# The scan's multiplier and addend pairs kept in PSUM instead of SBUF in a gated recurrence

### Which function is being tuned?

```python
def step(h, z_t):
    gate = jax.nn.sigmoid(h @ Wh.T + z_t @ Wz.T + b)
    h_new = jnp.tanh(h * leak + gate * z_t)
    return (h_new, h_new)
_, hs = jax.lax.scan(step, h_t, jnp.swapaxes(z, 0, 1))
...
x = x + _L0_cond_ref(x, cond_1024, ...)      # this is z
x = x + _L1_cond_ref(cond_1024, x, ...)      # out = z + hs
```

### What was edited?

`gl` is no longer a tensor in SBUF: the pairs of half c lie in columns 64 to 127 of the PSUM bank whose columns 0 to 63 hold the scan's result of that half. ScalarE's tanh of the gate and VectorE's addition write there, and the scan reads there and writes its result into the same bank. ScalarE's tanh of the gate has one more wait: for the addition into the same bank (`leaked`), which belongs to the same step and half.

```diff
--- before.py
+++ after.py
@@ -54,7 +54,9 @@
         pre_gate = [[bank(f"pre_gate{p}{m}") for m in range(C)] for p in range(2)]
         mlp = [bank(f"mlp{m}") for m in range(C)]
         pre_bank = [bank(f"pre{c}") for c in range(C)]
-        pre = [pre_bank[c][:, 0:2 * B].rearrange("p (b j) -> p b j", j=2) for c in range(C)]
+
+        pre, gl = ([pre_bank[c][:, i * 2 * B:(i + 1) * 2 * B].rearrange("p (b j) -> p b j", j=2) for c in range(C)]
+                   for i in range(2))
 
 
         ident = sb("ident", [P, P])
@@ -113,7 +115,6 @@
         yT = sb("yT", [P, C, TOK])
 
 
-        gl = sb("gl", [P, C, B, 2])
         h_hi = sb("h_hi", [P, C, B], F16)
         h_lo = sb("h_lo", [P, C, B], F16)
 
@@ -569,8 +570,9 @@
 
             def gate_tanh(n, s):
                 for c in range(C):
+                    act.wait_ge(leaked, 2 * (TB * n + s) + c + 1)
                     act.wait_ge(gate_in, 2 * (TB * n + s) + c + 1)
-                    act.activation(gl[:, c, :, 0], pre_gate[n % 2][c][:, s * B:(s + 1) * B],
+                    act.activation(gl[c][:, :, 0], pre_gate[n % 2][c][:, s * B:(s + 1) * B],
                                    ACT.Tanh, scale=gate_scale).then_inc(gate_out, 1)
 
             def state_tanh(n, s):
@@ -696,7 +698,7 @@
 
             def leak_h(c, state, n, s):
 
-                dve.scalar_tensor_tensor(gl[:, c, :, 1], state, leak_col[:, c:c + 1],
+                dve.scalar_tensor_tensor(gl[c][:, :, 1], state, leak_col[:, c:c + 1],
                                          zp[:, n % 2, c, s, :, 1], ALU.mult, ALU.add).then_inc(leaked, 1)
 
             def scan(n, s):
@@ -707,7 +709,7 @@
 
                     dve.tensor_tensor_scan(pre[c].rearrange("p b j -> p (b j)"),
                                            zp[:, n % 2, c, s, :, :].rearrange("p b j -> p (b j)"),
-                                           gl[:, c, :, :].rearrange("p b j -> p (b j)"),
+                                           gl[c].rearrange("p b j -> p (b j)"),
                                            0.0, ALU.mult, ALU.add).then_inc(pre_made, 1)
 
             def rest_of_h(n, s):
```

### Where does the old version spend its time?

How to read it: one execution, slowest core, us unless ns; L and a number is a source line. 1 busy time by engine, 2 the same in 40 slices (tenths; PEclk the granted TensorE clock), 3 DMA queues, 4 the chain that set the end, 5 groups by cost and what they waited for, 6 DMA issues and landing times.

```text
span 465.8 us, 13396 instructions
## 1 busy us (share of the span) xinstructions
PE 426.9 (92%) x4485; PEld 288.1 (62%) x4501; DVE 376.7 (81%) x1840; ACT 261.3 (56%) x1728; POOL 28.8 (6%) x40
## 2 busy tenths in 40 slices
PE   6888999999999999999999999999999999996643
PEld 5344766667676767666666767676666667674532
DVE  4236688988888888888888888888888888888676
ACT  2010466665656566666656565666666565656443
POOL 3000000001010101010000101010101001010000
PEclk9999999999999999999999999999999999998655
DMA  8950123125353533414152535244241535150201
GB/s 299 421 213 1 46 75 64 59 81 91 93 91 93 91 93 61 116 33 92 68 92 92 92 92 91 93 66 116 35 85 68 92 91 92 49 90 2 47 1 46
DMA packets 11307, 42.12 MB, mean 90 GB/s; under 512 B 1475, under 2 KB 2150, under 8 KB 10214
## 3 DMA queue, kind: packets, MB, share of 16 engines
q0 software_dynamic: 4032, 14.68, 19.2%
q1 hardware_dynamic: 7200, 26.58, 16.6%
q10 hardware_dynamic: 6, 0.00, 0.0%
HBM read 18.19 MB, written 23.07 MB: 89 GB/s over the span
## 4 chain that ended last, share of the span: by engine, by line
PE 75%; DVE 15%; ACT 5%; issue 5%; POOL 0%; DVEq 0%; POOLq 0%; ACTq 0%
PE pre_gate L429 14%; PE pre_gate L423 13%; PE mlp L324 12%; PE mlp L290 12%; PE pre_gate L290 11%; PE mlp L265 7%; DVE pre L708 6%; ACT gl L573 4%; DVE v_sb L660 3%; DVE h_lo L717 2%; PE pre_gate L457 2%; DVE u_sb L660 1%; DVE zp L667 1%; ACT h_hi L580 1%; PE mlp L438 1%
## 5 line engine op out<-in xcount | busy, mean ns | idle before, releaser
L708 DVE TENSOR_TENSOR_SCAN pre<-zp,gl 128x64 f32<-128x64 f32 x512 | 123.9, 287 | 49.2 <-ACT gl L573 48.7
L423 PEld LDWEIGHTS pre_gate<-h_hi,wh_part 128*128 128x128 f16 x2040 | 80.7, 97 | 96.5 <-ACT h_hi L580 90.4
L580 ACT ACTIVATE h_hi<-pre 128x32 f16<-128x32 f32 x512 | 97.4, 198 | 60.9 <-DVE pre L708 60.2
L573 ACT ACTIVATE gl<-pre_gate 128x32 f32<-128x32 f32 x512 | 74.0, 197 | 95.5 <-PE pre_gate L429 90.5
L423 PE MATMUL pre_gate<-h_hi,wh_part 128*128 128x32 f16 x2040 | 107.2, 180 | 19.0 <-ACT h_hi L580 18.0
L699 DVE SCALAR_TENSOR_TENSOR gl<-h_all,leak_col,zp 128x32 f32<-128x32 f32 x510 | 104.2, 246 | 0.0
L581 ACT ACTIVATE h_all<-pre 128x32 f32<-128x32 f32 x512 | 95.7, 191 | 0.0
L429 PE MATMUL pre_gate<-h_lo,wh_part 128*128 128x32 f16 x1020 | 85.1, 183 | 5.5 <-DVE h_lo L717 2.9
L717 DVE TENSOR_TENSOR h_lo<-h_all,h_hi 128x32 f16<-128x32 f32 x512 | 80.5, 186 | 6.6 <-ACT h_all L581 5.7
L429 PEld LDWEIGHTS pre_gate<-h_lo,wh_part 128*128 128x128 f16 x1020 | 56.2, 98 | 17.2 <-DVE h_lo L717 9.9
L290 PE MATMUL mlp<-xT,down 128*128 128x512 f32 x120 | 65.6, 632 | 0.0
(11 more groups left out here) (118 smaller groups left out, 420.6 us busy)
## 6 DMA issues: line engine op xcount, KB each, us to landing
w<-in_W SPq DMA_DIRECT2D x8, 1024.0 KB, 13.9
xT<-in_x SPq DMA_DIRECT2D x16, 512.0 KB, 4.3
out<-z_hi SPq DMA_DIRECT2D x14, 512.0 KB, 5.0
out<-z_lo POOLq DMA_DIRECT2D x14, 512.0 KB, 8.3
out<-h_all POOLq DMA_DIRECT2D x14, 512.0 KB, 5.3
wT<-in_Wt SPq DMA_DIRECT2D x1, 512.0 KB, 12.9
out<-yT SPq DMA_DIRECT2D x1, 512.0 KB, 2.7
w<-in_w SPq DMA_DIRECT2D x1, 256.0 KB, 2.9
```

The lines of the kernel that those rows point to most:

```text
L423: pe.matmul(pre_gate[n % 2][m][:, s * B:(s + 1) * B], wh_part[:, w, k, m * P:(m + 1) * P], h_hi[:, k, :], start=False, stop=False, skip_gr ...
L573: act.activation(gl[:, c, :, 0], pre_gate[n % 2][c][:, s * B:(s + 1) * B], ACT.Tanh, scale=gate_scale).then_inc(gate_out, 1)
L580: act.activation(h_hi[:, c, :], pre[c][:, :, 1], ACT.Tanh, scale=0.5).then_inc(hi_made, 1)
L708: dve.tensor_tensor_scan(pre[c].rearrange("p b j -> p (b j)"), zp[:, n % 2, c, s, :, :].rearrange("p b j -> p (b j)"), gl[:, c, :, :].rear ...
```

### What were the times without the change?

| | before |
|---|---|
| median of 3 runs | 467.02 us |
| the profiled execution's own time | 467.52 us |
| its span in the trace | 465.8 us |
| TensorE busy (matmuls) | 426.9 us, 92% |
| VectorE busy | 376.7 us, 81% |
| ScalarE busy | 261.3 us, 56% |
| one scan, mean (512 of them) | 287 ns |
| one tanh of the gate, mean (512) | 197 ns |
| one addition in `leak_h`, mean (510) | 246 ns |

### What was predicted before the run?

It took the loop and TensorE's filling as close to balance, the chain of waits being mostly TensorE. 95 tanh x 40 ns gain 3.8 us, less a little TensorE takes back: 463.6 us, range 458.5 to 475.

### Faster or slower?

Slower: a run takes 1.4% more time than it did.

| | before | after |
|---|---|---|
| median of 4 runs each | 467.26 us | 474.9 us |
| lowest and highest | 466.3, 471.95 us | 474.23, 476.57 us |
| profiled execution, span | 467.52, 465.8 us | 476.57, 474.8 us |
| the first half's scan starts: first step, last step | 52.6, 462.1 us | 54.0, 471.2 us |
| the 255 steps between (the loop) | 409.5 us | 417.2 us |

The ratio is 1.0141, with a 95% interval of 1.0081 to 1.0201: the change made the kernel slower by 1.4%. The loop alone is 7.7 us longer. The last two rows of the table are read from the single records of the scans.

A forecast was written before the change was run, and what follows sets the result against it.

The forecast's parts named there:

- the new wait as a dependence: Gate's tanh must wait for the addition; the second tanh may lose some tens of ns, but the second scan queues anyway.
- ScalarE's gain in PSUM: The gate's tanh (197 ns), writing PSUM instead of SBUF, gains 0 to 50 ns, estimated at 40 ns.
- VectorE's part: The scan, reading its pairs from PSUM, stays at 287 ns; the addition's write into PSUM may get dearer.
- Its strongest way to a slower kernel: Scan takes turns reading and writing one PSUM bank: 63 ns per scan, up to 489 us; chance of slower 0.28.
- The number of steps that pay: The gate's tanh has 4% of the chain, 18.6 us or some 95 tanh, each gaining 40 ns.

### Why the kernel became slower, and the prediction wrong

**The main cause.** The kernel became slower, 474.9 against 467.26 us, because the gate's tanh got a second wait, written ahead of the one that matters. With two waits, the trace has a semaphore instruction of its own on ScalarE before each tanh, and its record names its semaphore: as the change has it, the one that the gate's matmul raises, and with the two lines exchanged the one that the addition raises (alone in 498 of the 512 tanh; the first tanh of a block can have further waits). So the wait written last becomes the separate instruction. As the change has it, that instruction begins some 36 ns after the matmul's end, and the tanh starts 72 ns after it: 108 ns from matmul to tanh, against 37 ns before. This lies in the recurrence's loop and is paid in nearly every one of the 256 steps. With that wait alone, and the pairs left in SBUF, the kernel took 486.03 us; with a wait in its place that had been met before the first step, it took 485.82 us; with the wait for the addition written behind the one for the matmul, 467.88 us, as before the change. The changed kernel with just these two lines exchanged took 458.75 us. So the price is the position of the wait, not the dependence and not PSUM.

**The sum as measured.** From the first step's scan to the last step's, the wait in front of the other costs 16.2 us (425.7 against 409.5 us, with the pairs in SBUF and the wait that was met before the first step). The pairs in PSUM gain 8.5 us (409.5 against 401.0 us, with the waits in the better order). The difference, 7.7 us, is what the change made of the loop (409.5 to 417.2 us). The two parts add up, because the same loop sets the pace of nearly every step. The 8.5 us have two sources: 4.8 us lie in steps most of which became 26 ns shorter (18 ns the first tanh, 4 ns the first scan), and 3.7 us in the second and the fifth step of the blocks, where VectorE's side work begins earlier beside the second scan; why it does was not tested.

**The step of the prediction that failed.** It looked at the new wait as a dependence: when do the additions end, and does the tanh then have to wait? It answered that the second tanh might start some tens of ns later and that the second scan queues behind the first anyway. That answer holds: with the waits in the better order the second tanh starts 153 ns after the first instead of 94, and the step is still shorter than before, 1516 against 1542 ns. What it put at nothing is the wait itself: it takes time on ScalarE, 71 ns between the matmul and the first tanh (108 against 37 ns), though the addition it waits for ended some 180 ns before (the first addition ends 1190 ns after the step's first scan starts, the first tanh starts at 1373 ns).

**ScalarE's gain in PSUM was taken too large.** The prediction had 40 ns for each tanh, by analogy with ScalarE's reads (387 against 437 ns). It was 18 ns (the first tanh of a step went from 200 to 182 ns in the middle blocks). The analogy was weak from the start: the 387 ns are a Gelu, the 437 ns a copy that reads every second element, so those two rows differ in more than the memory. The Trainium skill (Perfetto Trace Analysis, Optimizing Scalar/DVE Operations) gives about 93 ns of access overhead for ScalarE on SBUF and 51 ns on PSUM; the trace agrees in the direction, with less than half of that difference.

**VectorE's part was nearly right.** The prediction left the scan as it was and took the addition's write as perhaps dearer; they went from 287 to 283 ns and from 246 to 254 ns. Its strongest way to a slower kernel, that the scan would take turns reading and writing one bank (63 ns more for each), doesn't occur. The 474.9 us lie just inside its range of 458.5 to 475 us, and it gave a slower kernel a chance of 0.28; but nothing in it stood for the cost that came, nor for the 3.7 us of VectorE's side work, so that the time fell inside the range is luck.

**The number of steps that pay was taken far too small.** The prediction counted 95 of 256 steps, from the tanh's 4% of the chain of waits, since TensorE had 75% and was over 90% busy. In fact 70 ns more in the loop made the 255 steps 16.2 us longer (255 x 70 ns is 17.9 us), and most steps followed the 26 ns less in the other direction too. So the loop set nearly every step in both directions. Too much taken for each tanh and too few steps that pay nearly cancelled: 3.8 us of gain were forecast, and 4.8 us came in the steps other than the second and the fifth of the blocks. That too is luck. TensorE's share of the chain was no evidence against the loop: with the extra wait that had been met before the first step, nearly every step was 70 ns longer, and the chain by engine still read:

```profile
PE 73%; DVE 15%; issue 6%; ACT 5%; DMA 0%; ACTq 0%; DVEq 0%
```

TensorE does set some steps once the loop is shorter. In the kernel with the pairs in PSUM and the waits in the better order, the eighth step of a block keeps 1557 ns: there the state's matmuls end 1331 ns after the first scan's start, in the next step 1290 ns after it (medians of the middle blocks). The sixteenth keeps 1598 ns, though its matmuls end after 1292 ns; what holds it was not traced.

**Read with care.** After the change the profile put 98.2 us of ScalarE's idle time down to the addition and led its chain through VectorE, 65% of the span. With the pairs in SBUF and an extra wait that depends on nothing in the loop, 104.6 us stood under the matmul, in a step as long as with the wait for the addition in that place (1611 and 1612 ns). The name is inferred: the second addition happens to end 0.02 us ahead of the first tanh, which needs the first addition alone. And the semaphore instruction between the matmul and the tanh stands in no row.

### What carries over to other kernels?

If an operation on the critical loop gets a second wait, write first the wait that is met last (shown here for ScalarE alone); here the other order cost 70 ns a step, 16 us in all. Before believing a wait's name in a profile, exchange the order of the waits or put in a wait that is long met: a true dependence keeps its price, a wait's position doesn't. And where two engines are nearly balanced, read the repeated step from one operation's start to the next, step by step, rather than the chain's shares.

### What was not expected of the hardware?

- With two waits ahead of the gate's tanh, the wait written last became an instruction of its own on ScalarE, and the tanh started 72 ns after that instruction began when it was the one met last.
- The first tanh of a step (128x32) took 182 ns into PSUM and 200 ns into SBUF, in otherwise equal middle blocks; one scan with its pairs in PSUM took 283 ns, 4 ns less than out of SBUF.
- In the second and the fifth step of each middle block, VectorE's first side operation starts about 514 ns after the first scan's start with the pairs in SBUF, some 30 ns after the second scan's end, and about 382 ns after it with the pairs in PSUM, while the second scan still runs. In most other steps that have such an operation it starts while the second scan runs in both cases (390 and 382 ns), in the third and the tenth in neither (514 and 504 ns). In the kernel with PSUM and the better order these two steps gain 131 and 138 ns where most others gain 26, so they are 0.27 of 0.61 us gained in a block. Why they overlap in the one case and not in the other was not tested.
